# Expert routing at the end of an attention stage: scatters issued after the attention, places from two products, one router block interleaved with the last block's chain

## The chip, the cores and the metric

The kernel runs on one core of a Trainium2 chip. Its time is the device time of one execution in microseconds (us). The engines are named as in the profile: PE (TensorE, matmuls), DVE (VectorE), ACT (ScalarE), POOL (GpSimd) and SP (SyncE, which here only issues DMAs).

## What is computed

Two layers over 2048 tokens of width 128. Each adds a gated attention part and a gated feed-forward part to the residual stream `x`, both behind a layer norm with scale and shift from a conditioning vector. Layer 0 has a spectral attention and a ternary FFN. Layer 1 has a full attention of 16 heads of width 8 and a mixture of 8 experts, of which each token takes the two with the best router scores:

```
h = _layernorm(x) * (1 + ca) + sa
x = x + ga * _L1_attn_ref(h, ...)             # softmax attention, 16 heads, then fc
h = _layernorm(x) * (1 + cb) + sb
scores = relu(h @ rw1 + rb1) @ rw2 + rb2      # the router, 8 experts
gate = softmax over the two best experts
out = out + gate[:, e:e + 1] * (relu(h @ W1[e] + b1[e]) @ W2[e] + b2[e])
x = x + gb * out
```

## The kernel before, in words

Tokens are held as 16 tiles of 128, or 4 blocks of 512. The order of work on each engine is written out by hand, one program for each engine, and semaphores connect them.

The attention of layer 1 runs over 256 steps `s`. In a step PE computes four blocks of scores (L1283), ACT exponentiates them (L805), and PE multiplies the exponentials of two steps earlier with the values (`values`, L1138). In the last 20 steps PE has free places between these products, 40 in all. The table `tail` says which piece of the router stage for blocks 0 to 2 goes into each; `None` leaves a place empty, except that some empty places carry a filler product (`keep_warm`, L1158).

For each block b of 512 tokens the router stage is this chain:

- `turn_outputs` and `normalise` give the attention output, `heads`, `turned` (DVE, L1792) and `fc` project it, `residual` adds it to `x`. For block 3 this can only begin when the attention has ended, since it needs the last head group (turn 16).
- `block_stats`, `variance`, a square root (ACT, L625), `inverse` and `normal` are the layer norm; `normal` writes rows to `zx` (L1469), and `twin` copies them for the second choice.
- `turn_z` transposes the rows, then they are scaled and shifted (`hT`) and split in two parts for PE (`both_parts`, L1834 and L1836).
- `router(b, fb)`, four groups of three products (L1010 to L1012), each followed by a `relu`; `scores_turned` (L1214), a copy to `partT` (`parts_copied`, L1850), `router_scores` (L1227).
- `biased` (`sc`, L1855), `compared` and `ranked` (L1862 to L1878, DVE) find each token's two experts (`picks`).
- `places(b)` (PE, L1237 to L1244) counts for each token how many tokens before it picked the same expert, and `slots(b)` (DVE, L1887 to L1891) turns this into row numbers of a buffer in DRAM.
- POOL scatters the rows of the block to this buffer: 8 indirect DMAs a block, 32 in all (L601), in block order.

When all four blocks are counted, DVE makes a table of which expert each of 23 tiles of 256 rows belongs to (L1960 to L1988). SP then loads expert weights (L449), five tiles ahead, and, once all 32 scatters have landed (`sem.sent`), the rows of the tiles (`gz`, L457). The experts' loop starts with the first of these (PE, L1399 on). While PE waits for them it runs 8 filler products (`unread(3, 8)`, L992).

## Time and profile before

| | us |
|---|---|
| median of 3 runs | 1100.76 (1097.38 to 1102.38) |
| the profiled execution, its own time | 1101.76 |
| its span in the trace | 1099.9 |

The rows further down are of the profiled execution, with times from the start of its span; the 1.86 us between its time and its span lie outside all rows. A row of a timeline has the start, the duration, engine, line and operation, and in brackets how long the engine had been idle before it and what ended that. A product in full float32 shows as two matmuls in a row's count.

### The profile page before, as it was taken

Reading aid. Unit: us, or ns where it says so; the run is one execution under the profiler, and the core shown is the slowest. Engines: PE = TensorE matmul, PEld = TensorE weight load, DVE = VectorE, ACT = ScalarE, POOL = GpSimd, SP = SyncE. Lnnn points to the kernel's source line nnn. Section 1 sums busy time; section 2 is a strip of 40 time slices with the busy share of each in tenths; the row PEclk is TensorE's granted clock in tenths of the full one; section 3 lists DMA queues with packets and bytes.
Section 4 is the critical chain, followed back from the end, with each engine's and each line's share of the span. In section 5 each row is a group of like instructions: output and inputs, shape, how many; then the busy total and the mean of one; then the engine's idle time right before and its main releaser. Section 6 shows DMA issues by size and latency. Waiting matters only on the chain.

```text
span 1099.9 us, 20901 instructions
## 1 busy us (share of the span) xinstructions
PE 1009.3 (92%) x8302; PEld 534.2 (49%) x8302; DVE 841.1 (76%) x1208; ACT 786.2 (71%) x1520; POOL 176.5 (16%) x225
## 2 busy tenths in 40 slices
PE   3878999989999999999999999999999998669995
PEld 3635777853433333333333333333333434438994
DVE  4776443359889999999999999999999754344554
ACT  1665643357688999999999999998999775107663
POOL 1002300017560000000000000000100002443552
PEclk9999999999999999999999999999999999569997
DMA  7000000000000101110110111011000000044663
GB/s 295 1 1 0 1 1 0 1 1 1 1 1 3 32 1 32 32 31 2 32 32 2 31 32 31 2 31 32 2 2 2 2 1 21 27 142 132 197 187 122
DMA packets 35951, 41.17 MB, mean 37 GB/s; under 512 B 2924, under 2 KB 27119, under 8 KB 35472
## 3 DMA queue, kind: packets, MB, share of 16 engines
q1 hardware_dynamic: 33072, 32.83, 10.5%
q0 software_dynamic: 2496, 4.27, 1.1%
q10 hardware_dynamic: 288, 2.76, 0.6%
q8 instruction: 64, 1.05, 0.4%
q14 instruction: 31, 0.25, 0.1%
HBM read 25.36 MB, written 15.15 MB: 37 GB/s over the span
## 4 chain that ended last, share of the span: by engine, by line
DVE 51%; PE 38%; issue 3%; ACT 3%; DMA 3%; POOL 1%; another core or an unknown queue 0%; SPq 0%; POOLq 0%; ACTq 0%; DVEq 0%
DVE mx L1726 46%; PE ps L1010 5%; PE ps L1012 4%; PE ps L1011 4%; PE ps L1419 3%; PE ps L1085 3%; PE ps L1283 2%; PE ps L1138 2%; PE ps L1107 2%; PE ps L1049 1%; DMA x<-x_in 1%; PE ps L992 1%; PE ps L939 1%; PE ps L1116 1%; PE ps L1092 1%
## 5 line engine op out<-in xcount | busy, mean ns | idle before, releaser
L1726 DVE TENSOR_REDUCE mx<-ps 128x2 f32<-128x1024 f32 x512 | 586.1, 1214 | 20.8 <-PE ps L1107 20.7
L805 ACT ACTIVATE probs<-ps 128x512 f32<-128x512 f32 x1024 | 542.9, 597 | 64.8 <-PE ps L1283 50.4
L1138 PE MATMUL ps<-probs,V 128*16 128x256 f32 x4096 | 321.5, 384 | 10.2 <-ACT U L799 7.2
L1283 PE MATMUL ps<-Qb,Ks 32*128 32x512 f32 x1024 | 321.2, 496 | 0.1
L1107 PE MATMUL ps<-Ks,Qb 32*128 32x512 f32 x1024 | 254.3, 495 | 1.0 <-DVE mx L1726 0.7
L1283 PEld LDWEIGHTS ps<-Qb,Ks 32*128 32x128 f32 x1024 | 146.1, 181 | 211.6 <-issue 125.2
L1138 PEld LDWEIGHTS ps<-probs,V 128*16 128x16 f32 x4096 | 67.8, 94 | 139.2 <-issue 81.8
L1107 PEld LDWEIGHTS ps<-Ks,Qb 32*128 32x128 f32 x1024 | 94.7, 181 | 34.2 <-DVE mx L1726 18.4
L539 POOL TENSOR_SCALAR mhi<-mn 128x16 fp32r<-128x16 f32 x16 | 4.1, 259 | 419.5 <-DVE mn L1734 419.5
L858 ACT ACTIVATE eh<-ps,b 128x256 f32<-128x256 f32 x92 | 36.4, 474 | 28.0 <-PE ps L1012 27.9
L608 POOL DMA_INDIRECT yk<-ye,target x46 | 47.1, 1023 | 55.1 <-DVE ye L2053 45.9
L1683 DVE TENSOR_TENSOR act_b<-bf,act_b 128x512 fp32r<-128x512 f32 x16 | 11.1, 694 | 52.4 <-ACT bf L737 52.4
L601 POOL DMA_INDIRECT buf<-zx,slot x32 | 31.6, 988 | 86.1 <-issue 60.3
L1419 PE MATMUL ps<-w,eh 128*128 128x128 f32 x368 | 44.7, 275 | 0.0
L1419 PEld LDWEIGHTS ps<-w,eh 128*128 128x128 f32 x368 | 42.8, 192 | 0.0
L1085 PE MATMUL ps<-hT,AW 128*128 128x512 f32 x64 | 36.1, 654 | 1.3 <-ACT hT L631 1.3
L2004 DVE TENSOR_TENSOR ghl<-gh,ghh 128x256 fp32r<-128x256 f32 x23 | 10.0, 435 | 34.5 <-ACT ghh L848 26.2
L844 ACT ACTIVATE gh<-ps,modv,cv 128x256 f32<-128x256 f32 x23 | 13.3, 579 | 30.9 <-PE ps L1399 30.9
L1010 PE MATMUL ps<-ghh,w1h 128*128 128x256 f32 x92 | 28.1, 306 | 5.0 <-issue 2.7
L745 ACT ACTIVATE act_c<-ps,FW 128x512 f32<-128x512 f32 x16 | 11.0, 687 | 23.7 <-PE ps L1012 23.6
L1010 PE MATMUL ps<-act_a,h 128*128 128x512 f32 x64 | 25.7, 401 | 0.8 <-POOL act_a L513 0.8
L1012 PE MATMUL ps<-ghh,w1l 128*128 128x256 f32 x92 | 26.3, 286 | 0.0
(320 smaller groups left out, 1251.5 us busy)
## 6 DMA issues: line engine op xcount, KB each, us to landing
w<-moe_in SPq DMA_DIRECT2D x23, 512.0 KB
buf<-zeros SPq DMA_DIRECT2D x11, 792.0 KB, 6.1
gz<-buf SPq DMA_DIRECT2D x23, 132.0 KB
FW<-ffn_in SPq DMA_DIRECT2D x1, 2824.5 KB, 12.3
yin<-yk SPq DMA_DIRECT2D x4, 512.0 KB
SW<-spectral_in ACTq DMA_DIRECT2D x1, 1479.5 KB, 9.9
DW<-mods_in ACTq DMA_DIRECT2D x1, 1219.0 KB, 6.4
x<-x_in SPq DMA_DIRECT2D x4, 256.0 KB, 10.9
```

The source lines that it names most:

```text
L608: pool.indirect_dma_start(yk[:, :], bass.IndirectOffsetOnAxis(target[:, i % 2, q:q + 1], 0), ye[:, i % 2, q, :], None, bounds_check=2 * TO ...
L805: act.activation(probs[:, 4 * ((s + 2) % 4) + g, :], score(n), ACT.Exp, scale=SCALE1) \
L858: act.activation(eh[:, i % 2, fb, :], up_bank(fb)[:, 0:SLOTS], ACT.Relu, bias=b1[:, i, fb:fb + 1]) \
L1010: pe.matmul(to, w[0], v[0], start=start, stop=False)
L1011: pe.matmul(to, w[0], v[1], start=False, stop=False)
L1012: return pe.matmul(to, w[1], v[0], start=False, stop=stop)
L1085: pe.matmul(bank(item_bank("stack", n)), aw[("kw1", "qw1")[kq]][:, hg * P:hg * P + P], hT[:, tb * 512:tb * 512 + 512], start=True, stop=Tr ...
L1107: last = pe.matmul(bank(turn_bank("nat", k, pair) + g % 2), Qb[rows, hg, qt * P:qt * P + P], Ks[rows, hg, c * 512:c * 512 + 512], start=Tr ...
L1138: last = pe.matmul(ps[32 * g:32 * g + VW, 6, queries], V[:, kt, col:col + VW], probs[:, 4 * ((s + 2) % 4) + g, queries], start=(kt == 0 an ...
L1283: pe.matmul(score(n), Ks[rows, hg, kt * P:kt * P + P], Qb[rows, hg, :], start=True, stop=True).then_inc(sem.st_ready, 1)
L1419: last = pe.matmul(ps[:, 2 + i % 2, q * P:q * P + P], eh[:, i % 2, fb, q * P:q * P + P], w[:, i % 5, 1, fb * P:fb * P + P], start=(fb == 0 ...
L1726: dve.tensor_reduce(mx[:, k // 16 % 2, k % 16 // 4, k % 4, 2 * pair:2 * pair + 2], ps[:, at:at + 2, :], AX, ALU.max).then_inc(sem.bank_rea ...
```

## The change

It has these parts, in the order of the program.

1. `places(0)` leaves the table `tail`, the filler at its place 1 leaves too, and the scores of block 1 come one place later.
2. The running pick counts `upto` replace the block sums `part`: `ranked` makes four small additions on DVE in a chain where it made one reduction. `upto[:, 0]` holds each expert's base row divided by 128, so that one product with ones gives base and counts together. `places(b)` is then two products where it had 5 + b, and the final count is one where it was four.
3. `places(0)` and `places(1)` stand after the last `values`; `slots(0)` follows `ranked(1)` on DVE, `slots(1)` follows `normalise(16)`.
4. After the attention PE's order for block 3 (`turn_outputs(16)`, `heads(3)`, `fc(3)`) is mixed with the router of block 2 in another way. The `relu`s and the `partT` copy of block 2 go from DVE to ACT. ACT's copy of the last output (`U`) comes before the load of the square root's table.
5. `places(2)` goes between the same router groups of block 3 as before, but with its two products.
6. The fillers before the experts are split: four, then five once the first weights are split.
7. The index tables on POOL are a little longer (the limits of each expert are stored as absolute rows).

```diff
--- before.py
+++ after.py
@@ -346,8 +346,8 @@
         tail = (("heads", 0), None, ("fc", 0), ("heads", 1), None, ("fc", 1), ("heads", 2), None, ("fc", 2), None,
                 ("turn_z", 0), None, None, None, ("router", 0, 0), ("router", 0, 1), None, ("router", 0, 2), None,
                 ("router", 0, 3), None, ("scores_turned", 0), ("turn_z", 1), None, ("scores", 0), None,
-                ("router", 1, 0), ("router", 1, 1), None, ("router", 1, 2), None, ("places", 0), ("router", 1, 3),
-                None, ("scores_turned", 1), ("turn_z", 2), None, ("scores", 1), None, None)
+                ("router", 1, 0), ("router", 1, 1), None, ("router", 1, 2), None, ("router", 1, 3), None, None,
+                ("scores_turned", 1), ("turn_z", 2), None, None, ("scores", 1), None)
 
         reads = [sum(t[0] != "rows" for t in turns[:i + 1]) for i in range(len(turns))]
 
@@ -820,22 +820,27 @@
                 if s == 2:
                     act.wait_ge(sem.kq_done, len(stacks))
                 exps(s)
-            act.activation(idle_s[:, 0:1], cw["ones"][:, 0:1], ACT.Sqrt).then_inc(sem.tables, 1)
             act.wait_ge(sem.pv_ready, 256)
             act.activation(U[:, :], bank(6), ACT.Copy).then_inc(sem.u_copied, 1)
-
-
+            act.activation(idle_s[:, 0:1], cw["ones"][:, 0:1], ACT.Sqrt).then_inc(sem.tables, 1)
+
+            def relu(tb, fb):
+                act.wait_ge(sem.rh_ready, 4 * tb + fb + 1)
+                act.activation(rh[:, tb % 2, fb, :], bank(rh_bank(tb, fb)), ACT.Relu, bias=mw["rb1"][:, fb:fb + 1]) \
+                   .then_inc(sem.rh_copied, 1)
+
+            act.wait_ge(sem.sc_part, 1)
+            for fb in range(FB):
+                relu(2, fb)
             ln_std(3, 12)
+            act.wait_ge(sem.sc_part, 3)
+            act.wait_ge(sem.sc_ready, 2)
+            act.activation(partT[:, :], bank(part_bank(2)), ACT.Copy).then_inc(sem.rh_copied, 1)
             act.wait_ge(sem.zT_ready, TB * 3)
             act.activation(hT[:, 512 * 3:512 * 4], bank(first_turn), ACT.Identity, bias=modv[:, 9:10], scale=cv[:, 3:4]) \
                .then_inc(sem.hT_ready, 1)
-            act.wait_ge(sem.sc_part, 2)
             for fb in range(FB):
-                act.wait_ge(sem.rh_ready, 13 + fb)
-                if fb == 0:
-                    act.wait_ge(sem.rh_copied, 15)
-                act.activation(rh[:, 1, fb, :], bank(rh_bank(3, fb)), ACT.Relu, bias=mw["rb1"][:, fb:fb + 1]) \
-                   .then_inc(sem.rh_copied, 1)
+                relu(3, fb)
 
             def modulate(i):
                 act.wait_ge(sem.gT_ready, i + 1)
@@ -1219,8 +1224,10 @@
 
                 pe.wait_ge(sem.rh_copied, 5 * tb + 5)
                 pe.wait_ge(sem.moe_consts, 3)
-                if tb:
+                if tb > 1:
                     pe.wait_ge(sem.prod_made, tb)
+                elif tb:
+                    pe.wait_ge(sem.sc_read, 1)
                 else:
                     pe.wait_ge(sem.aux_ready, 3)
                 for qt in range(4):
@@ -1230,24 +1237,21 @@
 
             def places(tb):
 
-                pe.wait_ge(sem.index_real, 1)
-                pe.wait_ge(sem.sc_read, tb + 1)
-                pe.wait_ge(sem.picked, tb + 1)
+                if tb == 1:
+                    pe.wait_ge(sem.prod_made, 1)
+                else:
+                    pe.wait_ge(sem.sc_read, max(tb + 1, 2))
+                pe.wait_ge(sem.picked, 4 * tb + 1)
                 to = ps[:, last_turn, 0:4 * EXP].rearrange("p (q e) -> p q e", e=EXP)
-                pe.matmul(to, cw["ones"][0:1, :], wide(index_f[0:1, base_at:base_at + EXP], [1, 4, EXP], 1),
-                          start=True, stop=False, skip_group_check=True)
-                for q in range(3):
-                    pe.matmul(to[:, q + 1:4, :], cw["ones"], wide(picks[:, 4 * tb + q, :], [P, 3 - q, EXP], 1),
-                              start=False, stop=False, skip_group_check=True)
-                for b in range(tb):
-                    pe.matmul(to, cw["ones"], wide(part[:, b, :], [P, 4, EXP], 1), start=False, stop=False, skip_group_check=True)
-                pe.matmul(to, lower[:, :], picks[:, 4 * tb:4 * tb + 4, :], start=False, stop=True,
+                pe.matmul(to, lower[:, :], picks[:, 4 * tb:4 * tb + 4, :], start=True, stop=False, skip_group_check=True)
+                pe.wait_ge(sem.picked, 4 * tb + 4)
+                pe.matmul(to, cw["ones"], upto[:, 4 * tb:4 * tb + 4, :], start=False, stop=True,
                           skip_group_check=True).then_inc(sem.place_ready, 1)
 
             def ahead(n):
 
                 if tail[n] is None:
-                    if n == 1 or 5 < n < 14:
+                    if 5 < n < tail.index(("router", 0, 0)):
                         keep_warm()
                     return
                 stage, b = tail[n][0:2]
@@ -1342,27 +1346,29 @@
             for s in (254, 255):
                 for half in range(2):
                     values(s, half)
+            places(0)
             router(2, 0)
+            turn_outputs(16)
+            places(1)
+            heads(3)
             router(2, 1)
-            turn_outputs(16)
-            heads(3)
+            fc(3)
             router(2, 2)
-            places(1)
-            fc(3)
             router(2, 3)
             scores_turned(2)
+            pe.wait_ge(sem.rh_copied, 14)
             turn_z(3)
             router_scores(2)
-            for fb in range(FB):
-                if fb == 2:
-                    places(2)
-                router(3, fb)
+            router(3, 0)
+            router(3, 1)
+            places(2)
+            router(3, 2)
+            router(3, 3)
             scores_turned(3)
             router_scores(3)
             places(3)
-            for b in range(TB):
-                last = pe.matmul(ps[:, 2, 0:EXP], cw["ones"], part[:, b, :], start=(b == 0), stop=(b == TB - 1))
-            last.then_inc(sem.count_ready, 1)
+            pe.wait_ge(sem.picked, NT)
+            pe.matmul(ps[:, 2, 0:EXP], cw["ones"], upto[:, NT, :], start=True, stop=True).then_inc(sem.count_ready, 1)
 
             def turn_gates(tb):
                 pe.wait_ge(sem.gate_step, 5)
@@ -1387,7 +1393,9 @@
                 last.then_inc(sem.b2_ready, 1)
 
             pe.wait_ge(sem.tab_step, 1)
-            unread(3, 8)
+            unread(3, 4)
+            pe.wait_ge(sem.w1_lo, 1)
+            unread(3, 5)
             pe.wait_ge(sem.sc_read, TB)
             pe.wait_ge(sem.prod_made, TB)
 
@@ -1784,6 +1792,7 @@
             dve.tensor_scalar(lower[:, :], index_f[:, lower_at:lower_at + P], 0.0, None, ALU.is_gt).then_inc(sem.moe_consts, 1)
             dve.tensor_tensor(eb2g[:, :], mw["eb2"][0:EXP, :], gb[0:EXP, 1, :], ALU.mult).then_inc(sem.moe_consts, 1)
             dve.tensor_reduce(sel[:, :], ident.rearrange("p (f w) -> p w f", w=32)[:, 0:EXP, :], AX, ALU.add).then_inc(sem.moe_consts, 1)
+            dve.tensor_scalar(upto[:, 0, :], index_f[:, base_at:base_at + EXP], 1.0 / P, None, ALU.mult).then_inc(sem.moe_consts, 1)
 
             def turned(b):
                 dve.wait_ge(sem.oT_ready, b + 1)
@@ -1873,8 +1880,14 @@
                 dve.tensor_reduce(rank[:, :, :], cmp[:, :, :, :], AX, ALU.add).then_inc(sem.pick_step, 1)
                 dve.wait_ge(sem.pick_step, at + 5)
                 dve.tensor_scalar(picks[:, mine, :], rank[:, :, :], 2.0, None, ALU.is_lt).then_inc(sem.pick_step, 1)
-                dve.wait_ge(sem.pick_step, at + 6)
-                dve.tensor_reduce(part[:, tb, :], picks[:, mine, :].rearrange("p q e -> p e q"), AX, ALU.add).then_inc(sem.picked, 1)
+                for q in range(4):
+                    if q:
+                        dve.wait_ge(sem.picked, 4 * tb + q)
+                    else:
+                        dve.wait_ge(sem.pick_step, at + 6)
+                        dve.wait_ge(sem.picked, 4 * tb)
+                    dve.tensor_tensor(upto[:, 4 * tb + q + 1, :], upto[:, 4 * tb + q, :], picks[:, 4 * tb + q, :], ALU.add) \
+                       .then_inc(sem.picked, 1)
                 dve.tensor_tensor(chosen[:, mine, :, :], wide(rank[:, :, :], [P, 4, 2, EXP], 2),
                                   index_f[:, choice_at:choice_at + 2].unsqueeze(1).unsqueeze(3).broadcast_to([P, 4, 2, EXP]),
                                   ALU.is_equal).then_inc(sem.pick_step, 1)
@@ -1903,7 +1916,6 @@
             modulated(0)
             both_parts(0)
             block_stats(2)
-            twin(0)
             normalise(15)
             relu(0, 0)
             relu(0, 1)
@@ -1921,27 +1933,23 @@
             compared(0)
             ranked(0)
             relu(1, 2)
+            twin(0)
+            relu(1, 3)
             twin(1)
-            relu(1, 3)
-            slots(0)
             parts_copied(1)
             modulated(2)
             both_parts(2)
+            twin(2)
             biased(1)
             compared(1)
             ranked(1)
-            twin(2)
-            relu(2, 0)
-            relu(2, 1)
+            slots(0)
             normalise(16)
+            slots(1)
             turned(3)
-            relu(2, 2)
-            slots(1)
             residual(3)
             block_stats(3)
             variance(3, 12)
-            relu(2, 3)
-            parts_copied(2)
             inverse(3, 12)
             normal(3, 12, 16)
             biased(2)
```

PE, from the end of the attention. Before, the last `values` (L1138) were followed by the router of block 2 (L1010 to L1012), and the places of block 1 (L1237 to L1244) stood before the `fc` of block 3 (L1179):

```order
L1010 MATMUL ps<-hT_0,rw_0 128x512
L1011 MATMUL ps<-hT_1,rw_0 128x512
L1012 MATMUL ps<-hT_0,rw_1 128x512
L1237 MATMUL ps<-index_f,CW 128x32
L1240 MATMUL ps<-picks,CW 128x24
L1240 MATMUL ps<-picks,CW 128x16
L1240 MATMUL ps<-picks,CW 128x8
L1243 MATMUL ps<-part,CW 128x32
L1244 MATMUL ps<-picks,lower 128x32
L1179 MATMUL ps<-fcg,OnT 128x128 x4
```

Now, with lines moved down by some five, the places of blocks 0 and 1 (L1246, L1248) stand ahead of the `heads` of block 3 (L1172):

```order
L1143 MATMUL ps<-probs,V 16x256 x20
L1246 MATMUL ps<-picks,lower 128x32
L1248 MATMUL ps<-upto,CW 128x32
L1015 MATMUL ps<-hT_0,rw_0 128x512
L1016 MATMUL ps<-hT_1,rw_0 128x512
L1017 MATMUL ps<-hT_0,rw_1 128x512
L1129 MATMUL ps<-CW,U 128x128 x4
L1246 MATMUL ps<-picks,lower 128x32
L1248 MATMUL ps<-upto,CW 128x32
L1172 MATMUL ps<-CW,z 128x128 x4
```

What moved: the places of block 0 came here out of the attention, those of block 1 went ahead of `heads`, and each is two products.

DVE, the same stretch. Before, `slots(1)` (`prod`, `slot_f`, `slot`) stood behind the `relu`s of block 2 (`rh`) and `turned` (`OnT`):

```order
L1824 COPY zx<-zx 128x4x128
L1843 TENSOR_SCALAR rh<-ps,MW 128x512 x2
L1743 RECIPROCAL rden<-ps 128x16
L1747 TENSOR_TENSOR z<-ps,rden 128x4x32
L1792 COPY OnT<-ps 128x512
L1843 TENSOR_SCALAR rh<-ps,MW 128x512
L1887 TENSOR_TENSOR prod<-chosen,ps 128x64
L1889 TENSOR_REDUCE slot_f<-prod 128x8
L1891 CAST slot<-slot_f 128x8
```

Now `slots(0)` follows the picks of block 1, and `slots(1)` follows the normalising of turn 16 (`rden`, `z`):

```order
L1889 TENSOR_TENSOR upto<-upto,picks 128x8 x4
L1891 TENSOR_TENSOR chosen<-rank,index_f 128x64
L1900 TENSOR_TENSOR prod<-chosen,ps 128x64
L1902 TENSOR_REDUCE slot_f<-prod 128x8
L1904 CAST slot<-slot_f 128x8
L1751 RECIPROCAL rden<-ps 128x16
L1755 TENSOR_TENSOR z<-ps,rden 128x4x32
L1900 TENSOR_TENSOR prod<-chosen,ps 128x64
L1902 TENSOR_REDUCE slot_f<-prod 128x8
L1904 CAST slot<-slot_f 128x8
```

What moved: `slots(0)`, which stood in the attention, came here, and the `relu`s of block 2 are gone from DVE.

PE, the end of the router stage, places of block 3 and final count before:

```order
L1214 MATMUL ps<-rh,rw2p 32x512 x4
L1227 MATMUL ps<-sel,partT 128x8 x4
L1237 MATMUL ps<-index_f,CW 128x32
L1240 MATMUL ps<-picks,CW 128x24
L1240 MATMUL ps<-picks,CW 128x16
L1240 MATMUL ps<-picks,CW 128x8
L1243 MATMUL ps<-part,CW 128x32 x3
L1244 MATMUL ps<-picks,lower 128x32
L1364 MATMUL ps<-part,CW 128x8 x4
```

and now:

```order
L1219 MATMUL ps<-rh,rw2p 32x512 x4
L1234 MATMUL ps<-sel,partT 128x8 x4
L1246 MATMUL ps<-picks,lower 128x32
L1248 MATMUL ps<-upto,CW 128x32
L1371 MATMUL ps<-upto,CW 128x8
```

What changed: eight products and four of the count became two and one.

## Rows read from the trace of the kernel before

**Rows 1.** Stretches: length; PE, PEld, DVE, ACT, POOL busy (count); PEclk, DMA share, GB/s.

```profile
922.00:930.00 8.00, 5.72 (x53) 1.92 (x52) 3.15 (x10) 3.28 (x5) 3.49 (x4) 1.00 0.10 34
930.00:939.00 9.00, 6.58 (x40) 5.10 (x40) 5.97 (x20) 0.86 (x3) 1.21 (x2) 1.00 0.01 2
939.00:972.00 33.00, 22.32 (x86) 16.52 (x86) 11.33 (x36) 3.73 (x6) 14.58 (x15) 0.51 0.10 33
972.00:982.00 10.00, 9.68 (x17) 4.01 (x17) 4.37 (x16) 0.00 (x0) 7.68 (x8) 0.73 0.46 141
982.00:991.00 9.00, 1.26 (x5) 0.58 (x4) 3.53 (x5) 1.00 (x3) 0.10 (x1) 0.63 0.78 256
```

**Rows 2.** The chain that ended last, start, us, what.

```profile
981.13 5.78 DMA buf<-zx,slot
987.08 2.08 DMA gz<-buf
...
1073.62 2.23 DMA yk<-ye,target
```

**Rows 3.** Timeline of POOL: the scatters, and one write of the expert stage.

```profile
916.23 1.21 POOL L601 DMA_INDIRECT buf<-zx,slot  x1 [51.81 <-issue]
...
972.19 0.97 POOL L601 DMA_INDIRECT buf<-zx,slot  x1 [4.77 <-DVE slot L1891]
...
981.13 0.97 POOL L601 DMA_INDIRECT buf<-zx,slot  x1 [0.30 <-issue]
...
1029.97 1.44 POOL L608 DMA_INDIRECT yk<-ye,target  x1 [0.39 <-issue]
```

**Rows 4.** Timeline of PE, end of the attention.

```profile
864.71 0.39 PE L1158 MATMUL ps<-Ks 32*128 32x512 f32 x1
...
910.40 0.40 PE L1237 MATMUL ps<-index_f,CW 1*128 1x32 f32 x2
...
911.84 0.62 PE L1138 MATMUL ps<-probs,V 128*16 128x256 f32 x8
...
922.62 0.50 PE L1283 MATMUL ps<-Qb,Ks 32*128 32x512 f32 x2
923.05 1.45 PE L1138 MATMUL ps<-probs,V 128*16 128x256 f32 x17
...
927.70 2.25 PE L1138 MATMUL ps<-probs,V 128*16 128x256 f32 x17 [0.81 <-issue]
```

**Rows 5.** Timeline of ACT, the last exponentials.

```profile
920.54 1.08 ACT L805 ACTIVATE probs<-ps 128x512 f32<-128x512 f32 x2 [0.18 <-PE ps L1283]
926.34 1.08 ACT L805 ACTIVATE probs<-ps 128x512 f32<-128x512 f32 x2 [4.72 <-remote]
```

**Rows 6.** Waits of the whole span: the only one of its kind.

```profile
ACT probs L805 <- remote: 5.1, 2, 4.7
```

**Rows 7.** Timeline of DVE, from block 3's layer norm to the first weights.

```profile
938.89 0.17 DVE L1457 TENSOR_SCALAR ve<-mv 128x4 f32<-128x4 f32 x1
...
942.53 1.15 DVE L1469 TENSOR_SCALAR zx<-x,mv,rstd 128x128 f32<-128x128 f32 x4
...
971.16 0.17 DVE L1891 CAST slot<-slot_f 128x8 int32<-128x8 f32 x1
...
980.74 0.43 DVE L1994 CAST w1h<-w 128x512 fp32r<-128x512 f32 x1 [5.00 <-DMA w<-moe_in]
981.20 0.69 DVE L1996 TENSOR_TENSOR w1l<-w,w1h 128x512 fp32r<-128x512 f32 x1
```

**Rows 8.** Timeline of PE: places of block 3, final count, fillers.

```profile
966.82 0.60 PE L1237 MATMUL ps<-index_f,CW 1*128 1x32 f32 x2 [3.00 <-issue]
...
970.36 1.85 PE L1364 MATMUL ps<-part,CW 128*128 128x8 f32 x8
972.53 9.58 PE L992 MATMUL ps<-AW,CW 128*128 128x512 f32 x16 [0.32 <-DVE over L1960]
```

**Rows 9.** Timeline of SP: the loads of expert weights.

```profile
976.74 7.13 SPq L449 DMA_DIRECT2D w<-moe_in  x5
```

More of the change, by code:

```diff
@@ L126, in adaln_pair @@
         zeros = sb("zeros", [P, ROW])
-        index = sb("index", [P, 201], I32)
-        index_f = sb("index_f", [P, 201])
+        index = sb("index", [P, 257], I32)
+        index_f = sb("index_f", [P, 257])
         lower = sb("lower", [P, P])
@@ L191, in adaln_pair @@
         picks = sb("picks", [P, NT, EXP], side="right")
-        part = sb("part", [P, TB, EXP], side="right")
+        upto = sb("upto", [P, NT + 1, EXP], side="right")
         prod = sb("prod", [P, 4, 2, EXP], side="right")
@@ L490, in _ @@
             pool.iota(index[:, tile_at:tile_at + TILES], [[1, TILES]], base=0, channel_multiplier=0).then_inc(sem.index_made, 1)
-            pool.iota(index[:, limit_at:limit_at + 8], [[SLOTS, 8]], base=0, channel_multiplier=0).then_inc(sem.index_made, 1)
+            pool.iota(index[:, limit_at:limit_at + 64], [[TOK, EXP], [SLOTS, 8]], base=0, channel_multiplier=0).then_inc(sem.index_made, 1)
             pool.iota(index[:, base_at:base_at + EXP], [[TOK, EXP]], base=0, channel_multiplier=0).then_inc(sem.index_made, 1)
@@ L1839, in relu @@
             def relu(tb, fb):
-                if tb > 1 and fb == 0:
-                    dve.wait_ge(sem.sc_part, tb - 1)
                 dve.wait_ge(sem.rh_ready, 4 * tb + fb + 1)
```

4 lines of the change are left out of this document (2 added, 2 removed).

## The prediction, made before the result was known

> **What bounds the kernel now.** I read the chain that ended last first, since the change touches only the last 180 us. After the attention it follows block 3 through the router stage on PE and DVE, then POOL's scatters, then the landing of the last scatter, which starts at 981.13 and lands 5.78 later, then the first rows of the tiles, `gz`, 2.08 [rows 2]. Nothing in the experts' loop can start before that, at 989.16. Then the table of stretches: from 939 to 972 PE is busy 22.3 of 33 us at a granted clock of 0.51, the lower of its two levels, and DVE 11.3, so neither engine is full: this is a chain of short dependent pieces [rows 1]. POOL's timeline shows the scatters of a block 1.277 apart (972.19 to 981.13 is seven intervals) [rows 3]. 32 of them are 40.9 us of POOL; it has them in four batches, and the fourth waits for block 3. So the end of the scatters is what must move, and it is set by `slot` of block 3, which ends at 971.33, 0.86 before the first scatter of that block [rows 3, 7].
>
> The timelines around the end of the attention show one more thing. ACT finishes a pair of exponentials at 921.62 and takes the next at 926.34, though PE had computed its scores and gone on to the next pair by 922.62; the wait is put down to "remote", and it is the only wait of this kind of the whole span, 5.1 us in two pieces [rows 4 to 6]. PE too has gaps in its `values` then. It falls into the first batch of scatters, which begins at 916.23 and runs eight intervals, to 926.4 [rows 3].
>
> **The sum.** All of it is against the profiled execution, 1101.76 (span 1099.9), 1.0 above the median of the runs.
>
> *End of the attention.* The places of block 0 stand between 910.40 and 911.84, 1.4 us of a PE that is full there, and one filler is 0.4 [rows 4]. Both leave: -1.8. The scores of block 1 one place later are the same work. After 923.05 PE has 40 matmul records of `values` left; 17 take 1.45, so they need 3.4 and would end at 926.4, and they end at 929.95 [rows 4]. The scatters move behind the attention, so I take the pause as gone: -3.5. The attention then ends at 929.95 - 1.8 - 3.5 = 924.6.
>
> *First scatter.* The places of block 0 are now two products. Eight in block 3 took 966.82 to 970.36, 0.44 each at half clock [rows 8]; at full clock, as the stretch 922 to 930 has [rows 1], 0.22, so 0.45 for two. From the last product to the end of `slot` is 971.33 - 970.36 = 0.97, then 0.86 to POOL [rows 3, 7, 8]. The first scatter starts at 924.6 + 0.45 + 0.97 + 0.86 = 926.9, 10.7 later than before. That costs nothing as long as POOL is not the last to finish, and here it becomes so: the 32 scatters now run without a gap, and the last starts at 926.9 + 31 x 1.277 = 966.5. Before it was 981.13: -14.6.
>
> *Is block 3 ready for POOL?* Its first scatter is due at 926.9 + 24 x 1.277 = 957.5, so `slot` at 956.7. Before, it ended 41.4 after the attention (929.95 to 971.33). Less: on DVE the square root's input is ready at 939.06 and the rows start at 942.53, because a `relu` and the copy of `partT` stand between; on ACT now, this 3.5 becomes some 0.6 (-2.9). `fc` of block 3 has six places products (1.3) and one router group (0.7) fewer ahead (-2.0). Places of block 2: seven products to two, 5 x 0.44 (-2.2). Places of block 3: 3.5 us of products become one behind the counts, 0.44, while the counts are a chain of four additions at about 0.2, estimated from the 0.17 of such small operations [rows 7], where one reduction stood (-2.4). Together -9.5: 924.6 + 31.9 = 956.5. It is in time, by nothing. A microsecond of error here passes into the result one for one, and to the good side it gives nothing. The `relu`s on ACT are hidden, since ACT is busy 3.7 of the 33 us [rows 1]; if ACT held one up, 0.7 each.
>
> *Landing and rows.* The expert weights were issued 5.4 after that `slot`, at 976.74 [rows 7, 9]; the final count is now one product instead of four, so 4.4, at 960.9. Before, the last scatter, issued in the middle of these loads, landed in 5.78; in the clear such a write takes 2.23 [rows 2]. Now it starts at 966.5, 5.6 after the loads do and not 4.4, so it meets less of them. I take 4.0, between the two ends: landed 970.5. Then 0.2 and 2.08 to the rows: 972.8 against 989.16, -16.4.
>
> *Fillers.* PE now waits for the split of the first weights before its last five fillers, and behind these are queued the transposes of the first rows. The split began at 980.74, 4.0 after the issue, and ended at 981.89; so now at 966.1. Eight fillers took 9.58, so five take 6.0 [rows 7, 8] and end at 972.1, 0.7 before the rows. Free by a little. They also end closer to the rows than before, when PE was busy 1.3 of the 9 us from 982 to 991 and its clock was granted at 0.63 [rows 1]; a loop that starts at full clock would gain up to 1.3 us, which is in the range only.
>
> The experts' loop, its writes and the output are not touched. The work at the start (longer index tables on POOL, one small operation for `upto`) lies in idle time of both engines. Sum: 1101.76 - 16.4 is 1085.4; less the 1.0 to the median, and with about half a microsecond of the loop's clock, **1084**.
>
> **A rule against it.** The descriptors of these scatters are written by POOL. In the trace one write of the experts' stage took 1.44 instead of 0.97, while DVE was copying weights [rows 3]; the scatters around 972 to 981, with DVE busy 4.4 of 10 us, kept their 1.277 [rows 1, 3]. So the row bears out no general cost, but a bound: 1.74 for each. The Trainium skill, page "DMA: Bandwidth & Descriptors", section "SWDGE vs HWDGE vs iDMA", says that the descriptor rings which GpSimd writes are state in SBUF that VectorE locks GpSimd out of in its two-port mode. By that rule a POOL that is the bound would be slowed by each such copy; the trace shows it for single writes only.
>
> **The rivals.**
>
> *The pause stays.* If the 4.7 us are not the scatters' doing, the attention still ends late, everything shifts by 3.5: 1087.5. For it: the other three batches show no such wait. Against it: in 1024 exponentials it occurs only beside the first batch [rows 3, 6]. The Trainium skill, page "Runtime: NRT & Kernel Launch", section "Instruction fetch mechanics", says that each engine's code is fetched by DMA in blocks of 16 KiB, ahead of its use. By that a pause could be late code, which may stay or move elsewhere; no row here shows it.
>
> *The chain is late.* The clock falls earlier, or my four deductions are too large: if only half of the 9.5 came true, `slot` of block 3 ends at 961.2, the scatters end 4.5 later: 1088.5, or 1092 together with the pause.
>
> *POOL slows.* With 1.74 for each scatter the last starts at 926.9 + 54 = 980.8 and lands in the clear, 2.23 later; rows at 985.3: 1097, no measurable change.
>
> *Slower.* The same place, at a higher price: 32 scatters in one run, 4096 rows, may outrun the queue that takes them, so that POOL waits for each to drain. Before, never more than eight stood in a row. To be 5.5 us slower the rows would come at 994.7, the last scatter start at 990.4, so 2.05 for each; from 1.88 on nothing is gained. For it speaks only that the clear landing, 2.23, is longer than the interval, so several are always under way; against it, that eight in a row show no growth.
>
> **Chances.** The forecast 0.50 (by itself 1079 to 1087); the pause stays 0.22; the chain late, with or without the pause, 0.16; POOL slows to about no change 0.07; slower 0.05. Half a per cent, 5.5 us, is about what a measurement of this kernel can tell from no change. Faster than 1095.3 are the first three: 0.88; within it 0.08; slower 0.04, since the slower case can also end inside the bound. The range: low is 1078, the forecast with the landing in the clear (-1.8), the whole gain of the clock and 3 us of errors; high is 1093, the late chain with the pause, which leaves out the last two cases and little more.
>
> **What the new profile would show.** ACT's wait of 4.7 gone and no "remote" row; the attention's last `values` at about 924.6; 32 scatters from about 927 at even intervals of 1.28, the last at 966 to 967; `slot` of block 3 at 955 to 957; `partT` and eight `relu`s on ACT; the first rows at 972 to 974; the experts' loop as long as before. The prediction is wrong if gaps between the scatters of blocks 2 and 3 remain, if their interval exceeds 1.4, if the remote wait turns up again, or if the fillers end after the rows are there.

## The result, and the profile after

The changed kernel takes 1094.82 us (median of 20 runs, 1091.39 to 1100.89) against 1100.24 of the kernel before: a ratio of 0.9951, 95% interval 0.9935 to 0.9967. It is faster by 5.4 us, half a per cent, where 16.4 were forecast, and outside the range.

The profiled execution of the changed kernel took 1100.25, near the upper end of its runs. It was already 3.35 behind when it came to the scores of block 0 (`sc`, 904.71 against 901.36), which lie ahead of everything that the change moves but one filler of 0.4 us. `e4` below has the same program up to there and comes to it at 900.12, so the 3.35 are a difference between executions. So all positions below are counted from that instruction of the same trace.

**POOL**, timeline: the first of the scatters, the sixteenth, the seventeenth and the last.

```profile
930.21 1.21 POOL L601 DMA_INDIRECT buf<-zx,slot  x1 [62.24 <-issue]
...
949.77 0.97 POOL L601 DMA_INDIRECT buf<-zx,slot  x1 [0.30 <-issue]
954.82 0.97 POOL L601 DMA_INDIRECT buf<-zx,slot  x1 [4.08 <-DVE slot L1904]
...
974.37 1.47 POOL L601 DMA_INDIRECT buf<-zx,slot  x1 [0.31 <-issue]
```

The first stands at +25.5, as forecast (926.9 - 901.4). There is one gap, of 4.08, before block 2, and the last scatter stands at +69.7 in place of +65.1. Elsewhere the intervals held: 949.77 - 930.21 is fifteen of 1.30.

**DVE**, timeline: the scores, products and slots.

```profile
904.71 0.19 DVE L1862 TENSOR_TENSOR sc<-ps,MW 128x32 f32<-128x32 f32 x1 [0.96 <-PE ps L1234]
...
930.68 0.17 DVE L1904 CAST slot<-slot_f 128x8 int32<-128x8 f32 x1
...
941.82 0.19 DVE L1862 TENSOR_TENSOR sc<-ps,MW 128x32 f32<-128x32 f32 x1 [4.95 <-remote]
...
953.28 0.22 DVE L1900 TENSOR_TENSOR prod<-chosen,ps 128x64 f32<-128x64 f32 x1 [6.67 <-remote]
953.79 0.17 DVE L1904 CAST slot<-slot_f 128x8 int32<-128x8 f32 x1
...
963.99 0.20 DVE L1904 CAST slot<-slot_f 128x8 int32<-128x8 f32 x1
```

**PE**, timeline: the last `values`, and what those two DVE instructions waited for.

```profile
925.44 2.35 PE L1143 MATMUL ps<-probs,V 128*16 128x256 f32 x40
...
937.44 0.96 PE L1234 MATMUL ps<-sel,partT 128*128 128x8 f32 x8
...
947.87 0.61 PE L1248 MATMUL ps<-upto,CW 128*128 128x32 f32 x2
```

The attention ends at 927.79, +23.1, as forecast (924.6 is +23.2), and ACT's wait on "remote" of [rows 6] is gone. But the same kind of wait now stands twice in block 2's chain (and once, 2.2 us, before a `relu` of block 3 on ACT). PE has finished the scores at 938.40 and the product at 948.48; DVE reads them at 941.82 and 953.28, 3.4 and 4.8 later. I call such a time a stop: no record of any engine accounts for it.

**The chain that ended last**, from the slot table to the first rows. SP's pieces at L446 and L452 are register loads of an expert's number and of a tile's row, those at L449 the weight DMAs; pieces under 0.1 us are left out.

```profile
968.43 0.67 issue
969.09 0.71 SPq L449
969.81 0.72 SPq L449
970.53 0.71 SPq L446
971.25 0.73 issue
...
976.96 0.70 SPq L446
977.80 0.38 SPq L449
978.22 0.27 SPq L446
...
982.80 2.43 DMA gz<-buf
```

SP takes 0.7 us for every single instruction from 968.4 to 977.7, and then 0.16 to 0.4 for the same ones. Its five weight loads span 11.10 (969.81 to 980.91) where they spanned 7.13 [rows 9]. Only behind them does it load the three rows' numbers and come to its wait for the scatters, which were all in by then: the last packet of their queue ends at 977.0, 2.6 behind the start of the last scatter. The rows leave at 982.80 and are in at 985.23: +80.5, where +71.4 was forecast and +87.8 was before (987.08 + 2.08 [rows 2]).

So the rows gained 7.3 of 16.4. From there to the end of the span it is 113.2 us (1098.4 - 985.23), before 110.7: a loss of 2.4. Some 0.4 of it are there after the first tile's products, which run at the lower clock level until 991.5, 6.3 behind the rows' arrival, where it was 5.4 before. The rest builds up later in the loop, which the change doesn't touch; from PE's first product on the rows to the end the other executions of both kernels with edits take between 109.8 and 112.5, so I don't explain it. 7.3 - 2.4 is 4.9; measured were 5.4.

### The profile page after: what moved, and what is told of

The parts are those of the page before. It is cut to its first block, busy times and chain, and to the rows that moved or that the text cites. A ratio compares the mean times of both kernels' runs of the same rounds, so it can differ in the third digit from the quotient of the medians.

```text
span 1098.4 us, 20835 instructions
## 1 busy us (share of the span) xinstructions
PE 1004.7 (91%) x8261; PEld 529.7 (48%) x8261; DVE 839.5 (76%) x1216; ACT 789.4 (72%) x1525; POOL 177.8 (16%) x225
## 4 chain that ended last, share of the span: by engine, by line
DVE 51%; PE 31%; issue 11%; ACT 2%; DMA 2%; SPq 1%; POOL 1%; POOLq 0%; ACTq 0%; DVEq 0%
DVE mx L1734 46%; PE ps L1015 5%; PE ps L1016 4%; PE ps L1017 4%; PE ps L1427 3%; PE ps L1090 3%; PE ps L1112 2%; PE ps L1054 1%; PE ps L1287 1%; DMA x<-x_in 1%; PE ps L944 1%; PE ps L997 1%; PE ps L1121 1%; PE ps L1097 1%; DMA yin<-yk 1%
## 5 line engine op out<-in xcount | busy, mean ns | idle before, releaser
L805 ACT ACTIVATE probs<-ps 128x512 f32<-128x512 f32 x1024 | 542.6, 597 | 59.3 <-PE ps L1287 49.3
L601 POOL DMA_INDIRECT buf<-zx,slot x32 | 32.4, 1013 | 75.5 <-issue 71.4
L997 PE MATMUL ps<-AW,CW 128*128 128x512 f32 x44 | 24.7, 707 | 4.2 <-DVE w1l L2004 3.6
L1016 PE MATMUL ps<-ghl,w1h 128*128 128x256 f32 x92 | 26.6, 289 | 0.0
```

The lines of the kernel that those rows point to most:

```text
L805: act.activation(probs[:, 4 * ((s + 2) % 4) + g, :], score(n), ACT.Exp, scale=SCALE1) \
L1016: pe.matmul(to, w[0], v[1], start=False, stop=False)
```

## The experiments

Theory T1: scatters in flight on POOL's queue stop the other engines for a time, wherever they stand in the program. T2: the stops belong to a place in the program or to its code. The tables at the end of parts 3 and 4 hold the numbers of all runs.

### 1. What the stops follow

`e2`, the kernel before with no scatter ahead of the attention's end:

```diff
             pool.wait_ge(sem.buf_zero, 16 * 11)
+            pool.wait_ge(sem.pv_ready, 256)
```

> The kernel before with one wait more on GpSimd: no scatter leaves before the whole attention is accumulated, so block 0's and block 1's 16 scatters go out behind it, back to back. Nothing else is moved. Theory T1 (PE's signals to the other engines are held up only while scatters are in flight): the stop at the attention's end (VectorE's and ScalarE's waits on PE between 921.6 and 928.4) goes, so the attention ends about 3.5 us earlier; a similar stop of 3 to 5 us then appears later in the router chain; the time is within 3 us of the kernel before. Rival T2 (the stop belongs to a place in the program or to the code's loading, whatever the scatters do): the stop stays at the attention's end, and the whole is 0 to +2 us against before.

`e7`, the changed kernel with all scatters held until the last slots:

```diff
             pool.wait_ge(sem.buf_zero, 16 * 11)
+            pool.wait_ge(sem.slot_ready, 4)
```

> The changed kernel with no scatter sent before all four blocks' slots are made, so none is in flight during the router chain; all 32 leave in one row behind it. It computes the same. T1: the three late signals (the read of block 2's scores, the relu of block 3, the product of block 2's slots: 3.4, 2.7 and 4.8 us) disappear, and slots(3) ends 4 to 8 us sooner than in the changed kernel, counted from the attention's end; the whole is longer by about 41 us less the 28 us that the first scatters had of a start: +20 to +30 us. Rival T2 (the stops belong to the place in the program): the late signals stay at the same instructions with the same lengths, and slots(3) ends as in the changed kernel.

In `e2` the attention ends 4.6 sooner than before (at +24.0, 28.6 before: 929.95 in [rows 4]), and two waits of the kind turn up in the router behind it. DVE's timeline:

```profile
939.39 0.69 DVE L1851 COPY partT<-ps 128x512 f32<-128x512 f32 x1 [4.37 <-remote]
...
949.25 0.19 DVE L1856 TENSOR_TENSOR sc<-ps,MW 128x32 f32<-128x32 f32 x1 [7.93 <-remote]
```

In `e7` there is no "remote" wait left. DVE's timeline of it, the first scores and the three slots, which stand above for the changed kernel:

```profile
900.89 0.19 DVE L1863 TENSOR_TENSOR sc<-ps,MW 128x32 f32<-128x32 f32 x1 [0.96 <-PE ps L1235]
...
926.86 0.17 DVE L1905 CAST slot<-slot_f 128x8 int32<-128x8 f32 x1
...
941.79 0.17 DVE L1905 CAST slot<-slot_f 128x8 int32<-128x8 f32 x1
...
952.04 0.17 DVE L1905 CAST slot<-slot_f 128x8 int32<-128x8 f32 x1
```

Block 2's slots come 14.9 behind block 1's, not 23.1; block 3's follow after 10.3, as after (10.2). The stops cost the chain 8.2 us and follow the scatters, not the place: T2 fails. Without them block 3's slots would be at +51.2, 3.9 sooner than forecast (+55.1): the four deductions of the chain were too careful, not too large. The clock has a part in that: the forecast starts from the chain of before, where the granted clock was 0.62 in the mean from the attention's end to block 3's slots; in the changed kernel it was 0.72, in `e7` 0.84. As a whole `e7` took 17 us more than the changed kernel (ratios 1.0105 and 0.9951), under the 20 to 30 that were expected.

In `e7` SP's loads came while scatters were under way too, and its chain of waits shows the moment at which the pace changes, 8.5 us behind the first scatter (953.33; pieces under 0.1 us left out):

```profile
960.44 0.38 SPq L449
960.87 0.29 SPq L446
961.19 0.16 SPq L446
961.41 0.40 issue
961.84 0.70 SPq L449
962.56 0.71 SPq L449
963.30 0.70 SPq L452
```

### 2. SP's queue

`e4`, the changed kernel with the rows issued before the last three weights:

```diff
-            for i in range(5):
-                expert_weights(i)
+            expert_weights(0)
+            expert_weights(1)
             first = [row_of(i) for i in range(3)]
             sp.wait_ge(sem.sent, 16 * 2 * NT)
             for i in range(3):
                 rows_in(i, first[i])
+            for i in range(2, 5):
+                expert_weights(i)
```

> The changed kernel with SyncE issuing the weights of experts' tiles 0 and 1 alone ahead of the wait for the scatters and the first three row loads; those of tiles 2 to 4 come behind. Theory T1: SyncE's own issue, five weight loads at 0.7 us an instruction, ends last at the experts' start (the rows left at 982.8 although the scatters had landed by 977.7), so the rows leave 4 to 5 us earlier and the time falls by 3.5 to 5 us. Rival (the scatters' landing is last, or the slots are): the rows leave at the same time and the time is within 1 us of the changed kernel, or up to 2 us longer because the weights of tiles 2 to 4 come later.

PE takes the first rows at +75.1 in place of +80.7, with the last scatter where it was (+69.2 against +69.7). The ratio to before is 0.9909 against 0.9951, 4.6 us, though the intervals overlap by a little (0.9876 to 0.9942 here). The rows, 5.6 us sooner behind a last scatter that is 0.5 sooner, show that SP's queue did hold them up.

`e3`, block 0's places and slots back inside the attention (`places(0)` in a free place of `tail` behind block 1's last router group, `slots(0)` ahead of block 1's `partT`), and `e10`, both edits:

> The changed kernel with block 0's places, slots and so its 8 scatters back inside the attention, as in the kernel before. T1: 8 scatters go out inside the attention, a stop of 2 to 4 us comes back near its end, GpSimd's queue has 24 scatters left and is 10 us less the bound; block 3's slots set the last scatter. SyncE's weight issue still starts with the slot table, so the experts start within 2 us of the changed kernel: time -1 to +2 us against it. Rival (GpSimd's 32 scatters in one row are what sets the experts' start, and the gap in them what lost the gain): -3 to -6 us against the changed kernel.

> The changed kernel with both edits that each shortened it: block 0's places and scatters inside the attention, and the rows issued ahead of the last three weight loads. T1: both leave the last scatter at the same distance from the attention (968.9 and 969.3 us on one scale), so together they give what rows-first gives: within 1.5 us of it. Rival (they add): 2.7 us less than rows-first alone.

`e3` gave 2.7 us less than was measured for the changed kernel (against 1094.8 of its own runs, ratio 0.9926), more than I expected and less than its rival; but its interval (0.9899 to 0.9953) and the changed kernel's (0.9935 to 0.9967) overlap, and by these runs the gain isn't told from none. Its last scatter stands at +68.8, 0.9 sooner. Both edits together gave 0.9905 (0.9882 to 0.9928), about the same as rows-first alone. If they added it would be 0.9884, at the very edge of the interval; in the traces the rows come 1.2 sooner than with rows-first.

### 3. How many scatters, how close, how large

Six kernels. `e5` is the kernel before with 32 more scatters into a scratch tensor, in four batches of eight within the attention; the others vary it.

```diff
+                if grp in (4, 6, 8, 10):
+                    for k in range(4 * grp - 16, 4 * grp - 8):
+                        pool.indirect_dma_start(dump[:, :], bass.IndirectOffsetOnAxis(spots[:, k:k + 1], 0), zeros[:, :], None,
+                                                bounds_check=32 * P - 1, oob_is_err=False).then_inc(sem.dumped, 16)
```

> The kernel before with 32 more indirect scatters of zero rows of the same size into a scratch tensor, 8 each in four groups in the middle of the attention, where TensorE and ScalarE have no spare time. Nobody waits for them before the end. T1: each batch of 8 brings a stop of 3 to 6 us in the attention, seen as waits of ScalarE or VectorE that no instruction's end explains: 8 to 25 us more in all. Rival T2 (the stops belong to the router's code or its place): no such waits and under 1 us more.

`e6`: `pool.dma_start(dump[k * P:k * P + P, :], zeros[:, :])` in its place.

> The same as the run with dummy scatters, but each of the 32 is a plain transfer of the same bytes from the same queue, without an index list. If the stops come of the index lists' many descriptors made by GpSimd, they are missing here or shorter; if they come of any transfer on GpSimd's queue, they are as long as with the dummy scatters. T2: nothing in either.

`e11`: `zeros[:, 0:2]`, 8 bytes a row.

> The run with 32 dummy scatters again (8 each in four groups of the attention), but each writes 8 bytes a row in place of 528. If the bytes of the rows are what stops the other engines (each scatter moves 68 KB in a burst of 135 GB/s), the cost falls from 29 us to under 3 us; if it is the making of 128 descriptors by GpSimd and their handling, it stays at 20 to 30 us.

`e12`: 30 scatters, `2 * grp - 2` and the next in every group. `e13`: 28, four in every second group.

> The kernel before with 30 dummy scatters of full rows, two in each of the fifteen attention groups in place of eight in each of four. If every scatter in flight costs the other engines 0.9 us wherever it stands, this costs as much: 25 to 29 us. If the stop comes only once 4 or 5 of them have left in a row (in each batch of eight the engines ran on for 5.5 us after the first), it costs under 5 us.

> As the run with pairs, with 28 dummy scatters, four in each of seven groups. A price for every scatter: 23 to 27 us. A stop only behind 4 or 5 in a row: 0 to 10 us, since four stand just at that edge.

The attention is periodic, so the price of a batch is read from the distance between batches, free of what differs at the start of an execution. PE (two lines) and ACT in the first batch of `e5`, whose first scatter starts at 455.96, from their timelines; then its stretches:

```profile
461.03 0.50 PE L1291 MATMUL ps<-Qb,Ks 32*128 32x512 f32 x1 [0.57 <-issue]
464.64 1.05 PE L1146 MATMUL ps<-probs,V 128*16 128x256 f32 x8 [3.11 <-issue]
...
463.99 0.60 ACT L807 ACTIVATE U<-ps 128x512 f32<-128x512 f32 x1 [2.52 <-remote]
```

```profile
456.00:460.00 4.00, 4.00 (x51) 1.49 (x47) 3.87 (x4) 3.31 (x7) 3.10 (x3) 1.00 0.41 78
460.00:464.00 4.00, 0.96 (x8) 0.32 (x4) 1.23 (x1) 1.10 (x3) 3.07 (x4) 0.79 0.16 51
464.00:468.00 4.00, 3.36 (x23) 1.25 (x24) 1.57 (x2) 2.17 (x4) 1.78 (x2) 0.50 0.16 51
468.00:472.00 4.00, 4.00 (x27) 1.21 (x25) 3.14 (x5) 2.36 (x6) 0.00 (x0) 0.50 0.00 0
```

For 4 us everything runs at full pace beside the scatters. Then PE, DVE and ACT fall together from 4.00, 3.87 and 3.31 of 4 to 0.96, 1.23 and 1.10, while POOL alone goes on; and when they run again PE is at 0.50 of its clock for at least 8 us, twice as slow. The clock is a second price behind the stop: it stays at that level for 13.6 us behind this batch and for 6.8, 10.3 and 10.2 behind the others. It isn't paid everywhere: behind the stop of the kernel before the clock stayed at 1.00 [rows 1]. Plain transfers of the same bytes leave the same kind of stretch untouched, `e6`:

```profile
454.00:478.00 24.00, 23.52 (x260) 9.33 (x256) 23.93 (x24) 22.42 (x44) 5.11 (x9) 1.00 0.18 43
```

`e15`, the batches of eight again, but each pair waits until the pair before has landed:

```diff
                     for k in range(4 * grp - 16, 4 * grp - 8):
+                        if k and k % 2 == 0:
+                            pool.wait_ge(sem.dumped, 16 * k)
```

> The run with four batches of eight dummy scatters in the attention, but in each batch a pair leaves only when the pair before has landed. If the stop comes of scatters that pile up or follow without a break, the cost falls from 7.5 us a batch to under 2. If what counts is how many leave within some 10 to 20 us, it stays at 4 to 7.5 us a batch.

Its POOL timeline; a pair now leaves every 4.3 us:

```profile
453.60 1.20 POOL L589 DMA_INDIRECT dump<-zeros,spots  x1 [0.24 <-issue]
455.10 0.97 POOL L589 DMA_INDIRECT dump<-zeros,spots  x1 [0.30 <-issue]
458.14 0.96 POOL L589 DMA_INDIRECT dump<-zeros,spots  x1 [2.07 <-DMA dump<-zeros,spots]
459.41 0.97 POOL L589 DMA_INDIRECT dump<-zeros,spots  x1 [0.30 <-issue]
```

| kernel | scatters | distance of batches (from one start to a later one) | price of a batch | one run's time |
|---|---|---|---|---|
| `e6` plain | 8 x 4 | (682.59 - 454.76) / 3 = 75.94 | 0.0 | 1100.93 |
| `e5` | 8 x 4 | (706.57 - 455.96) / 3 = 83.54 | 7.6 | 1129.92 |
| `e11`, 8 bytes a row | 8 x 4 | (702.95 - 455.73) / 3 = 82.41 | 6.5 | 1125.40 |
| `e13` | 4 x 7 | (773.98 - 457.41) / 4 = 79.14 | 3.2 | 1117.57 |
| `e12` | 2 x 15 | (725.42 - 345.39) / 10 = 38.00 | 0.0 of 37.97 | 1112.53 |
| `e15`, pairs landed | 8 x 4 | (681.49 - 453.60) / 3 = 75.96 | 0.0 | 1097.74 |

The kernel before, with no dummies, has 75.95 over the same stretches of the attention ((682.90 - 455.05) / 3, POOL's `Qb`), so plain transfers cost nothing. The bytes account for 1.1 of the 7.6, and the number in all doesn't decide, but how many leave one behind the other: a pair is free, four cost 3.2, eight 7.6, and eight are free again if each pair has landed before the next. These are single runs, but the three distances of `e5` lie between 83.03 and 83.83 and those of `e15` between 75.78 and 76.13. One rival was not tested: pairs that wait for their landing also leave more slowly, two in 4.3 us where a row has two in 2.6. Pairs at that pace without a wait for the landing might be as free. `e12` was still 12 us longer than `e6` as a whole, though nothing of that lies between its second and twelfth pair: 4.5 was there before the first (345.39 against 454.76 - 3 x 37.97), and 5.2 more came between block 0's scores and the attention's end (35.7 apart against 30.5), where the router's pieces and real scatters are in the attention as well. Single runs of before lie 11 us apart on that chip, so I don't read that total.

### 4. Back in the kernels

`e9`, rows-first, and each pair of scatters waits until the pair before the last has landed, so up to four are in flight:

> The changed kernel with the rows issued ahead of the last three weight loads (as in the run with that edit alone), and with GpSimd holding each pair of scatters until the pair before the last has landed, so at most four are in flight. In the changed kernel each scatter leaves 1.28 us after the one before, whatever has landed. Theory T1a (a backlog of scatters is what slows the other engines): with four in flight the stops in the router chain (8.1 us between slots(1) and slots(2) in the changed kernel against none with the scatters held back) shrink to under 2 us each, slots(2) comes within 18 us of slots(1), and the whole is 2 to 6 us shorter than with the rows-first edit alone, if a scatter lands within 3 us of its issue. Rival T1b (any scatter in flight is enough): the stops stay, and the waits only spread the scatters out: 0 to +10 us against the rows-first edit alone.

A scatter lands so soon that POOL waited for landings 2.0 us in all, and nothing changed against rows-first alone: DVE's timeline has the stops as they were, and block 2's slots come 22.4 behind block 1's.

```profile
936.03 0.19 DVE L1869 TENSOR_TENSOR sc<-ps,MW 128x32 f32<-128x32 f32 x1 [4.91 <-remote]
```

`e14`, both edits of part 2, and the scatters of blocks 0 and 1 in landed pairs:

```diff
                 for t in range(4 * b, 4 * b + 4):
+                    if 0 < t < 8:
+                        pool.wait_ge(sem.sent, 16 * 2 * t)
```

> The changed kernel with block 0's places back inside the attention and the rows issued ahead of the last three weight loads, and with the scatters of blocks 0 and 1 sent in pairs, each pair only when the pair before has landed; those of blocks 2 and 3 in a row as before. If a pair that has landed leaves the other engines free, the stop at the attention's end (6.4 us before the scores of block 1 are read) and the one in block 2's chain go, slots(2) comes about 15 us after slots(1) as with the scatters held (17.0 with both edits and the scatters in a row), and the time is 1 to 4 us under the run with both edits, or about the same where GpSimd's own queue, 16 scatters behind slots(2) or behind the late pairs, ends last. If the landing of a pair doesn't help, the stops stay, and the pairs come out 0 to 8 us longer.

The stops are gone with the scatters under way: no wait is put down to "remote" any more. DVE's timeline:

```profile
898.91 0.19 DVE L1860 TENSOR_TENSOR sc<-ps,MW 128x32 f32<-128x32 f32 x1 [0.95 <-PE ps L1236]
...
925.28 0.17 DVE L1902 CAST slot<-slot_f 128x8 int32<-128x8 f32 x1
...
939.97 0.17 DVE L1902 CAST slot<-slot_f 128x8 int32<-128x8 f32 x1
...
950.24 0.29 DVE L1902 CAST slot<-slot_f 128x8 int32<-128x8 f32 x1
```

14.7 and 10.3, as with the scatters held. Now POOL ends last, as foreseen: its pairs of blocks 0 and 1 last until 946.70, the others follow in a row, and the last starts at 966.68, +67.8. The ratio is 0.9896 (0.9871 to 0.9921), some 11 us under before and the lowest of all, though not to be told from `e4` and `e10` (0.9909, 0.9905). SP again took 0.70 for an instruction during the unbroken row of blocks 2 and 3, in the chain of waits (pieces under 0.1 us left out):

```profile
963.46 0.70 SPq L452
964.17 0.69 SPq L452
...
969.17 2.19 DMA gz<-buf
```

`e16`, the kernel before with nothing but this: pairs for blocks 0 to 2.

```diff
                 for t in range(4 * b, 4 * b + 4):
+                    if 0 < t < 12:
+                        pool.wait_ge(sem.sent, 16 * 2 * t)
```

> The kernel before, with the scatters of blocks 0, 1 and 2 sent in pairs, each only when the pair before has landed; block 3's in a row. Nothing else is moved. If a run of scatters is what stops the other engines: the wait of 4.7 us at the attention's end goes (the dummy batches say 7.5 us for eight inside the attention, with the clock's part), the one in block 2's chain too, block 3's slots and so the last scatter come 5 to 9 us sooner and the time falls by 5 to 9 us against before, as much as the whole change brought or more. Rival (these stops lie beside other work that is needed anyway, block 3's long chain): 0 to -3 us.

0.9958 (0.9944 to 0.9971), 4.4 us in the medians: two lines bring nearly what the whole change brought (0.9951). In the trace block 1's slots are 2.9 sooner, and the later slots and the rows at PE 2.8 (table below; the last scatter only 1.9, since POOL with its pairs is the last there): the stop at the attention's end and no other. The second and third batch of before cost nothing, since 19.8 and 14.9 between the slots are the same in both. So the rival was right about these two, and the result lies between it and the expectation.

The pairs did not bring back all that the first batch costs. With no scatter there (`e2`) the attention ended 4.6 sooner than before, here 2.9. The other 1.7 is the clock: it fell to its lower level for the last 40 `values`, which took 4.04 where they take 2.35 at 1.00 (the changed kernel above), though PE had been busy 5.00 of 5.00 us up to 921. Why it fell, no run shows. PE's timeline of `e16`:

```profile
921.09 4.04 PE L1140 MATMUL ps<-probs,V 128*16 128x256 f32 x40
```

| kernel | block 0's scores at | slots 1 | slots 2 | slots 3 | last scatter | first rows at PE | ratio to before |
|---|---|---|---|---|---|---|---|
| before | 901.36 | +35.1 | +54.9 | +69.8 | +79.8 | +87.9 | |
| changed | 904.71 | +26.0 | +49.1 | +59.3 | +69.7 | +80.7 | 0.9951 |
| `e2` | 901.17 | +30.5 | +57.9 | +72.9 | +82.9 | +90.8 | 1.0026 |
| `e16` | 899.40 | +32.2 | +52.1 | +67.0 | +77.9 | +85.1 | 0.9958 |
| `e7` | 900.89 | +26.0 | +40.9 | +51.2 | +92.9 | +97.6 | 1.0105 |
| `e3` | 904.63 | +30.2 | +47.8 | +58.8 | +68.8 | +78.7 | 0.9926 |
| `e4` | 900.12 | +26.0 | +48.3 | +59.2 | +69.2 | +75.1 | 0.9909 |
| `e9` | 898.95 | +26.0 | +48.4 | +59.3 | +70.0 | +75.4 | 0.9915 |
| `e10` | 900.09 | +30.3 | +47.2 | +58.2 | +68.2 | +73.9 | 0.9905 |
| `e14` | 898.91 | +26.4 | +41.1 | +51.3 | +67.8 | +72.6 | 0.9896 |

## Why the prediction was wrong

*End of the attention* (-1.8, -3.5): right within half a microsecond, +23.1 against +23.2 (0.4 of the forecast's -1.8 is the filler, which lies ahead of the point from which I count), and so was the *first scatter*.

*"The scatters move behind the attention, so I take the pause as gone"*: this step failed. The pause is gone from that place only. I had seen that it falls into a batch of scatters and drew half of the conclusion: if the scatters cause it, it goes where they go, and the change sent 16 without a break into the chain on which everything waits. There it costs 8.2, by `e7`. What was late was block 2, for which POOL had to be fed at the sixteenth interval and of which I had checked nothing. The stops reached the result in a smaller size, since block 2's slots had a margin: without stops they start at +40.9 (`e7`), and POOL needed them only some 4 us later. Block 3's, which I had checked, were in time in the changed kernel, because the deductions in *Is block 3 ready for POOL?* were 3.9 too small and the gap at block 2 gave them more time. The last scatter came 4.6 later than forecast: the gap of 4.08 (3.8 beyond the usual 0.30) and 0.8 of longer intervals.

*Landing and rows*: this step failed as well, for another 4.5. I counted when the last scatter would land and forgot who was waiting for it. SP stood behind five weight loads and three register loads, and at 0.7 an instruction it came to its wait 5.6 us after the last packet of the scatters. `e4` gives the size: 5.6 at the first rows. The landing itself took 2.6 where I had put 4.0, which took a little of this back. In the kernel before this was hidden, because its last scatter came later against these loads.

*Fillers*: they ended at 979.52, ahead of the rows, and cost nothing. The clock's "up to 1.3" went the other way by some 0.4: with the rows late, PE stood idle for 5.84 before them, and its products ran at the lower level for 0.9 us longer than before.

Of the rivals, *the pause stays* and *the chain is late* each had a part of this, but both had the shift from one cause that I took for two. *POOL slows* was not seen: sixteen scatters in a row kept 1.30, and the second sixteen too (974.37 - 954.82 is fifteen of 1.30).

The Trainium skill, page "DMA: Bandwidth & Descriptors", section "SWDGE vs HWDGE vs iDMA", has VectorE locking GpSimd out of its descriptor rings. The trace shows at most 0.8 us of that over 31 intervals; what hurt was the opposite direction, POOL's scatters stopping the others.

What a stop is stays open. That it is a matter of instructions reaching the engines is argued, not shown, and a part of the record speaks against it. For it: SP's pace of one in 0.70 us, whatever the instruction, and that PE had done x51 to x58 matmuls before the stop in the dense attention but took 7 to 9 us and x35 to x41 in the thinner router. The Trainium skill, page "Runtime: NRT & Kernel Launch", section "Instruction fetch mechanics", says that code is fetched by DMA in 16 KiB blocks ahead of its use. The number of such blocks does not differ: the DMA view of the changed kernel (first two lines) and of `e7` have the same, with stops and without:

```profile
q8 instruction: 64, 1.05, 0.4%
q14 instruction: 32, 0.26, 0.1%
```

Nor does a block arrive in the stops. In both stops of the changed kernel and in that of the kernel before (922.6 to 927.7) the DMA view has packets of the scatters' queue alone; of the four stops of `e5` and the two of `e2` one each has a block in it. The changed kernel's first, 938.4 to 941.82:

```profile
q0 software_dynamic: 89, 0.17, 14.9%
```

So a whole block that comes late is not what ends most of these stops; whether instructions are held up on a later part of their way, no run here tells. Nor is it explained why the second and third batch of the kernel before are free, or why the second row of sixteen in the changed kernel slowed SP but left no such wait on DVE or ACT. T1 holds where it was tried in a full attention and in block 2's chain, not "wherever".

## What to carry to other kernels

A wait that no instruction accounts for, next to a burst of indirect DMAs, belongs to the burst: moving the burst moves the wait, so look at what it will then lie beside. Send indirect DMAs in pairs that have landed, while a critical chain or a full engine runs beside them and POOL has the time (4.3 us a pair where a row takes 2.6), and in a row only when nobody else has work. When a transfer is made earlier, check what stands ahead of the waiting instruction in the queue that waits for it.

## What the runs showed of the hardware

- Eight indirect DMAs of 128 rows in a row in a full attention cost TensorE, VectorE and ScalarE some 7.6 us (6.5 with 8 bytes a row), four cost 3.2, two none, and eight in landed pairs none (`e5`, `e11`, `e13`, `e12`, `e15`, one run each). Eight plain DMAs of the same bytes from the same queue cost none (`e6`).
- The first stop begins 5 to 9 us behind the first of the row. Beside such a row, from 8.5 us behind its first scatter on in `e7`, SyncE issues one instruction in 0.70 us, where the same take 0.16 to 0.4.
- After it TensorE's clock was granted at 0.50, 1.2 GHz, for 6.8 to 13.6 us (the four batches of `e5`), in an attention that otherwise ran at 1.00 from 280 us on; behind the one stop of the kernel before it stayed at 1.00.
